# A transformer block, a GRU and two further layers on eight cores: the first attention unit reordered, other counts of idle products in the GRU

**Profile.** The page is one execution under the profiler, slowest core; times in us unless marked ns, Lnnn a source line. Parts: engine busy times, 40 slices in busy tenths (PEclk is TensorE's granted clock), DMA queues, the critical chain, the costliest instruction groups (busy, mean ns, idle before and its releaser), DMA issues.

```text
span 284.2 us, 13360 instructions; the slowest of 8 cores (282.7 to 284.2 us)
## 1 busy us (share of the span) xinstructions
PE 269.3 (95%) x5303; PEld 223.2 (79%) x5303; DVE 225.0 (79%) x1355; ACT 119.6 (42%) x561; POOL 144.0 (51%) x390
## 2 busy tenths in 40 slices
PE   8889999999999898999999899999999999999996
PEld 7666686878888888988887677877878777787785
DVE  4748758767777676456556999999999999999996
ACT  3558445445287454334344524333332333323221
POOL 3649939999442255455531254544443444343342
PEclk9999999999999998699999999999999999999999
DMA  5998999230000000000000000000000000000000
GB/s 126 291 318 241 249 319 323 109 112 2 0 3 2 2 3 2 6 2 5 5 3 2 2 3 5 3 12 3 6 5 2 15 2 3 2 15 3 3 2 13
DMA packets 5438, 15.84 MB, mean 56 GB/s; under 512 B 1024, under 2 KB 1664, under 8 KB 5248
## 3 DMA queue, kind: packets, MB, share of 16 engines
q1 hardware_dynamic: 4816, 14.42, 16.5%
q10 hardware_dynamic: 560, 0.58, 1.0%
HBM read 14.74 MB, written 0.26 MB: 53 GB/s over the span
## 4 chain that ended last, share of the span: by engine, by line
PE 44%; DVE 42%; DMA 6%; issue 4%; ACT 2%; SPq 1%; DVEq 0%
PE ps L447 14%; PE ps L773 8%; DVE ps L1596 6%; PE ps L570 5%; DMA raw<-qkv_w 5%; DVE ps L1601 4%; DVE cubed L1610 4%; DVE th_h L1590 4%; PE ps L931 4%; DVE cubic L1606 3%; PE ps L546 3%; PE ps L782 2%; DVE s_p L1652 1%; DVE s_p L1640 1%; DVE Pp L1666 1%
## 5 line engine op out<-in xcount | busy, mean ns | idle before, releaser
L570 PE MATMUL ps<-idle 128*128 128x128 bf16 x964 | 84.5, 220 | 0.4 <-DVE s_bp L1546 0.2
L931 PEld LDWEIGHTS ps<-th_h,J_h 128*128 128x128 f16 x2048 | 61.8, 96 | 27.0 <-ACT th_h L1193 26.1
L931 PE MATMUL ps<-th_h,J_h 128*128 128x48 f16 (+1 forms) x2048 | 73.6, 176 | 4.8 <-ACT th_h L1193 0.6
L570 PEld LDWEIGHTS ps<-idle 128*128 128x128 bf16 x964 | 57.0, 97 | 1.2 <-DVE s_bp L1546 0.4
L1193 ACT ACTIVATE th_h<-ps 128x16 f16<-128x16 f32 x127 | 23.4, 184 | 81.2 <-DVE ps L1596 81.2
L1610 DVE TENSOR_TENSOR_SCAN cubed<-cubic 128x64 f32<-128x64 f32 x128 | 36.6, 286 | 0.0
L1859 POOL TENSOR_TENSOR V__149<-Pp,Kt 128x64 f32<-128x64 f32 x32 | 10.2, 320 | 48.6 <-DVE Pp L1666 48.6
L773 PE MATMUL ps<-hp,hh_b 128*128 128x32 f16 (+2 forms) x768 | 31.9, 176 | 2.0 <-DVE hp L1496 1.2
L773 PEld LDWEIGHTS ps<-hp,hh_b 128*128 128x128 f16 x768 | 26.1, 97 | 5.3 <-DVE hp L1496 3.6
L1596 DVE SCALAR_TENSOR_TENSOR ps<-ps,cubed 128x16 f32<-128x16 f32 x127 | 23.5, 185 | 1.3 <-PE ps L931 0.2
L1601 DVE SCALAR_TENSOR_TENSOR ps<-ps,cubed 128x16 f32<-128x16 f32 x127 | 23.5, 185 | 0.1
(11 more groups left out here) (270 smaller groups left out, 649.5 us busy)
## 6 DMA issues: line engine op xcount, KB each, us to landing
raw<-qkv_w SPq DMA_DIRECT2D x6, 768.0 KB, 8.9
raw_wo<-out_w SPq DMA_DIRECT2D x4, 512.0 KB, 12.9
raw<-qkv_w SPq DMA_DIRECT2D x3, 512.0 KB, 7.9
f_raw<-ffn_w SPq DMA_DIRECT2D x2, 512.0 KB, 16.3
f_raw<-ffn_w SPq DMA_DIRECT2D x1, 1024.0 KB, 16.2
ada_sb<-ada_w SPq DMA_DIRECT2D x1, 768.0 KB, 11.1
hh<-w_hh SPq DMA_DIRECT2D x1, 768.0 KB, 12.5
ih_raw<-w_ih SPq DMA_DIRECT2D x1, 768.0 KB, 5.2
```

The source lines that it names most:

```text
L570: pe.matmul(ps[:, bank, 512 - P:512], idle[:, :], idle[:, :], start=False, stop=False, skip_group_check=True)
L931: return pe.matmul(copies(bank, c * B, many), J_h[:, w_, kk, c * P:c * P + P], repeated(th_h[:, k % 2, part, kk * B:kk * B + B], many), st ...
```

**Starting point.**

| | before |
| --- | --- |
| time, median of 3 runs | 285.46 us (285.34 to 286.71) |
| the profiled execution's own time | 285.95 us |
| its span on the slowest core (core 6) | 284.2 us, mean granted clock 0.988 |
| spans of the eight cores | 282.7 to 284.2 us |
| TensorE matmul busy | 269.3 us (95%) |
| VectorE busy | 225.0 us (79%) |
| ScalarE busy | 119.6 us (42%) |
| GpSimd busy | 144.0 us (51%) |
| granted clock in the 40 slices | full in all but one, 0.6 in the 17th (about 113.7 to 120.8 us) |
| DMA | busy to about 60 us of the span |

**Reference program.**

```python
x1 = _ln(x) * (1.0 + scale1) + shift1
qkv = (x1 @ qkv_w + qkv_b).reshape(Bc, Tc, 3, H, DH)
q, k, v = (qkv[:, :, 0], qkv[:, :, 1], qkv[:, :, 2])
attn = jnp.einsum('bthd,bshd->bhts', q, k) * scale
attn = jax.nn.softmax(attn, axis=-1)
attn_out = jnp.einsum('bhts,bshd->bthd', attn, v).reshape(Bc, Tc, INNER)
attn_out = attn_out @ out_w + out_b
x = x + gate1 * attn_out
...
def cell(h, x):
    gi = x @ W_ih + b_ih
    gh = h @ W_hh + b_hh
    i_r, i_z, i_n = jnp.split(gi, 3, axis=-1)
    h_r, h_z, h_n = jnp.split(gh, 3, axis=-1)
    r = jax.nn.sigmoid(i_r + h_r)
    z = jax.nn.sigmoid(i_z + h_z)
    n = jnp.tanh(i_n + r * h_n)
    h_new = (1.0 - z) * n + z * h
    return (h_new, h_new)
```

**Modification.** The first unit's query and key weights are split in two parts, heads 0 and 1 first and heads 2 and 3 after them, with semaphores `early_hi` and `early_lo` of their own for the first part. On ScalarE the first unit's queries stand ahead of all copies of the next unit's weights, and the second half of the first unit's values is copied by ScalarE, no more by VectorE. On VectorE the first unit's softmax (normalise and two of the four transposes) stands ahead of the next unit's first key, and `weights_low(1, 2)` stands behind that unit's second key; one other low half moves from GpSimd to VectorE (`second_k`). On GpSimd the split of the second output weights moves one unit later. In the GRU the counts of idle products change: 12 after the first step's products (none before), 7 at the last of the early steps (3 before), 4 in steps with a float32 product (3 before), and 2 at the second place of each later step (1 before).

```diff
@@ -66,6 +66,7 @@
 ADA_ORDER = (SCALE1, SHIFT1, GATE1, SCALE2, SHIFT2, GATE2)
 
 
+TWO_HEADS = (slice(0, 2 * DH), slice(2 * DH, HU * DH))
 SOFT = ("max", "sub", "sum", "recip", "norm", "tr0", "tr1", "tr2", "tr3")
 GRU_PE = ("r", "hn", "z")
 GRU_ACT = ("r", "i_n", "z", "n", "zc")
@@ -87,7 +88,7 @@
 
 COPIES, COPY_AT = 6, 64
 GRU_COPIES, EARLY_COPIES, EARLY_COPY_AT, F32_COPY_AT = 4, 3, 168, 256
-GRU_MORE, GRU_MORE_F32, L2_MORE, RK_MORE, RK_FIRST_MORE = 7, 3, (6, 4, 4, 8, 4, 4), 6, 12
+GRU_FIRST_MORE, GRU_MORE, GRU_MORE_LATE, GRU_MORE_F32, L2_MORE, RK_MORE, RK_FIRST_MORE = 12, 7, 3, 4, (6, 4, 4, 8, 4, 4), 6, 12
 
 EARLY = 10
 GATES = ("r", "z", "n")
...
@@ -393,6 +394,8 @@
                         if u == 2:
 
                             sp.wait_ge(*((first_k, 1) if kc else (first_v, 1)))
+                        if u == 3 and kc:
+                            sp.wait_ge(second_k, 1)
                     sp.dma_start(flat(raw[:, s, kc, :, :]), qkv_w[u, :, kc, :]).then_inc(ld_w[s][kc], 16)
 
             def load_wo(u):
@@ -465,13 +468,16 @@
 
             def project_qk(u, h):
                 s, n = u % 2, HU * u + h
-                if h == 0 and u:
-                    pe.wait_ge(wlo0, 3 * u + 1)
-                    pe.wait_ge(wlo1, 3 * u - 1)
+                if h == 2 and not u:
+                    pe.wait_ge(wlo0, 2)
+                    pe.wait_ge(first_q, 1)
+                    pe.wait_ge(first_k, 1)
                 hs_ = slice(h * DH, h * DH + DH)
                 for t, (banks, ev, v_ev) in enumerate(((QB, q_ev, va_ev), (KB, k_ev, vd_ev))):
 
                     if h == 0 and u:
+                        pe.wait_ge(wlo0, 3 * u + t)
+                        pe.wait_ge(*((second_k, 1) if u == 1 and t else (wlo1, 3 * u - 2 + t)))
                         pe.wait_ge(v_ev, u)
                     elif n >= 2:
                         pe.wait_ge(ev, n - 1)
@@ -483,20 +489,18 @@
 
                 hs_ = slice(0, DH)
                 pe.wait_ge(xhi, 2 * KC)
-                halves = ((QB, 1, first_q), (KB, 2, first_k))
-                for t, (banks, kc0, kc1) in enumerate(halves):
+                for t, banks in enumerate((QB, KB)):
                     to = ps[:, banks[0], 0:TOK]
-                    pe.wait_ge(whi0, t + 1)
-                    pe.wait_ge(first_hi, t + 1)
+                    pe.wait_ge(early_hi, KC * (t + 1))
                     for c in range(KC):
                         pe.matmul(to, W_hi[:, 0, c, t, hs_], x_hi[:, c, :], start=c == 0, stop=False)
                     for c in range(KC):
                         pe.wait_ge(xlo, 2 * c + 2)
                         pe.matmul(to, W_hi[:, 0, c, t, hs_], x_lo[:, c, :], start=False, stop=False)
-                for t, (banks, kc0, kc1) in enumerate(halves):
+                for t, banks in enumerate((QB, KB)):
                     to = ps[:, banks[0], 0:TOK]
                     for c in range(KC):
-                        pe.wait_ge(*((kc1, 1) if c else (wlo0, kc0)))
+                        pe.wait_ge(early_lo, KC * t + c + 1)
                         r = pe.matmul(to, W_lo[:, 0, c, t, hs_], x_hi[:, c, :], start=False, stop=c == KC - 1)
                     r.then_inc(qk_mm, 1)
 
@@ -853,15 +857,14 @@
                     made = late_made(t) // 6
                     bank = LATE_BANK[LATE_GROUPS[made][0] if made < len(LATE_GROUPS) else "z"]
                     if t + 1 < EARLY:
-                        if t:
-                            idle_more(GRU_MORE_F32, bank)
+                        idle_more(*((GRU_MORE_LATE if made < len(LATE_GROUPS) else GRU_MORE, bank) if t else (GRU_FIRST_MORE, LATE_BANK["n"])))
                         continue
                     if t + 1 == EARLY:
                         pe.wait_ge(gi_dn, 2 * KC)
                     for i, (gate, read) in enumerate((("r", "r"), ("z", "zc"))):
                         pe.wait_ge(gru_act, gate_at(t, read))
                         ahead(i, gate, t + 1)
-                        idle_more(1 if i else GRU_MORE_F32 if with_f32(t) else GRU_MORE, bank)
+                        idle_more(2 if i else GRU_MORE_F32 if with_f32(t) else GRU_MORE, bank)
 
             last_blocks = ((last_key_ps, wk_p, KEY_BLOCKS), (proj_ps, wo_p, PROJ_BLOCKS))
 
@@ -1024,20 +1027,25 @@
             act.wait_ge(consts, 1)
             norm(1)
             for third in range(3):
+                if third == 2:
+                    query(0, 0)
                 act.wait_ge(ld_first[third], 16)
-                act.activation(W_hi[:, 0, 0, third, :], raw[:, 0, 0, third, :], ACT.Copy).then_inc(whi0, 1)
-                act.activation(W_hi[:, 0, 1, third, :], raw[:, 0, 1, third, :], ACT.Copy).then_inc(first_hi, 1)
+                if third < 2:
+                    for c in range(KC):
+                        act.activation(W_hi[:, 0, c, third, TWO_HEADS[0]], raw[:, 0, c, third, TWO_HEADS[0]], ACT.Copy).then_inc(early_hi, 1)
+                own = TWO_HEADS[1] if third < 2 else slice(0, HU * DH)
+                for c in range(KC):
+                    act.activation(W_hi[:, 0, c, third, own], raw[:, 0, c, third, own], ACT.Copy).then_inc(first_hi if c else whi0, 1)
                 if third == 0:
                     for c in range(KC):
                         for i in range(2):
                             high(c, i, (mod_pool, 5 + i) if c else (modn, 5 + i))
             for u in range(NU):
                 for h in range(3):
-                    query(u, h)
+                    if u or h:
+                        query(u, h)
                     if u == 0:
-                        if h:
-                            weights_high(1, h - 1)
-                            weights_high1(1, h - 1)
+                        continue
                     elif u + 1 < NU:
                         weights_high(u + 1, h)
                         weights_high1(u + 1, h)
@@ -1060,14 +1068,20 @@
                     out_high(u - 1, 0)
                 query(u, 3)
                 if u == 0:
-                    weights_high(1, 2)
-                    weights_high1(1, 2)
+                    for third in range(3):
+                        weights_high(1, third)
+                    for third in range(2):
+                        weights_high1(1, third)
                 if u:
                     out_high(u - 1, 1)
                 value(u)
                 if u:
                     out_high(u - 1, 2)
                 exp(u)
+                if u == 0:
+                    act.wait_ge(v_mm, 2)
+                    act.activation(V[:, 0, 1, :], ps[:, VB[1], :], ACT.Copy).then_inc(vd_ev, 1)
+                    weights_high1(1, 2)
                 if u:
                     out_high(u - 1, 3)
             for h in range(HU):
@@ -1320,26 +1334,40 @@
             for i in range(2):
                 dve.wait_ge(modn, 3 + i)
                 modulate(0, i, SHIFT1, Ad)
-            weights_low(0, 0)
+            def first_low(third, c, part, made, count, done):
+
+                own = TWO_HEADS[part]
+                dve.wait_ge(made, count)
+                TT(W_lo[:, 0, c, third, own], raw[:, 0, c, third, own], W_hi[:, 0, c, third, own], Su).then_inc(done, 1)
+
+            for c in range(KC):
+                first_low(0, c, 0, early_hi, c + 1, early_lo)
             for c in range(KC):
                 for i in range(2):
                     low(2 * c + i + 1, c, i)
-            dve.wait_ge(first_hi, 1)
-            TT(W_lo[:, 0, 1, 0, :], raw[:, 0, 1, 0, :], W_hi[:, 0, 1, 0, :], Su).then_inc(first_q, 1)
-            weights_low(0, 1)
-            dve.wait_ge(first_hi, 2)
-            TT(W_lo[:, 0, 1, 1, :], raw[:, 0, 1, 1, :], W_hi[:, 0, 1, 1, :], Su).then_inc(first_k, 1)
+            for c in range(KC):
+                first_low(1, c, 0, early_hi, KC + c + 1, early_lo)
+            for third, last in enumerate((first_q, first_k)):
+                first_low(third, 0, 1, whi0, third + 1, wlo0)
+                first_low(third, 1, 1, first_hi, third + 1, last)
 
             for u in range(NU):
                 if u:
                     soft_sum(u - 1)
+                if u == 1:
+                    soft_norm(0)
+                    soft_turn(0, range(2))
                 key(u, 0)
-                if u:
+                if u == 1:
+                    soft_turn(0, range(2, BT))
+                elif u:
                     soft_norm(u - 1)
                     if u in ADA_UNIT:
                         ada_add(ADA_UNIT[u])
                 key(u, 1)
-                if u:
+                if u == 1:
+                    weights_low(1, 2)
+                elif u:
                     soft_turn(u - 1, range(BT))
                 key(u, 2)
                 if u == NU - 1:
@@ -1362,11 +1390,14 @@
                 if u:
                     out_low(u - 1, 1)
                 soft_a(u)
+                if u == 0:
+                    dve.wait_ge(whi1, 2)
```

(15 more changed lines are left out.)

**Predicted.** TensorE, busy for 95% of the span, was taken as the bound, so only waits or low-clock time could be won: 285.46 - 0.8 (attention) - 0.4 (GRU clock) = 284.3 us, 8 times in 10 between 283.0 and 285.7 us.

**Effect.** Run time stayed within half a per cent, up by 0.43%.

The changed kernel took 287.39 us (median of 16 runs, 285.63 to 294.93), the kernel before 286.02 us in the same comparison (16 runs). The ratio is 1.0043, with a 95% interval of 1.0026 to 1.0060: slower, by 0.3 to 0.6%.

A forecast was written before the change was run, and what follows sets the result against it.

The forecast's parts named there:

- the starting value: Whole kernel: the time of 285.46 us from which the prediction subtracted its expected gains.
- attention would win 0.8 us on the slowest core: Attention, slowest core: 0.9 us and 0.4 us of TensorE waits go, 0.5 us come back, leaving 0.8 us won.
- the wait for a query: Attention, slowest core: scores wait 0.9 us for a query behind a weights copy on ScalarE; the query now stands ahead.
- the two waits for the transposes: Attention, slowest core: two TensorE waits of 0.4 us; the first unit's should go, the second is left.
- The split of the first weights by pairs of heads: Attention's first projections: they start little earlier by pairs of heads, counted as nothing.
- ScalarE's later copies: Attention: the next projection waits for the next unit's copies, made later and in one row, and the values; 0.5 us back.
- the way to the other side: GRU and attention's end: longer steps and late loads outweigh the 0.8 us won, about 286.3 us; slower given 0.08.
- longer GRU steps: GRU, adverse case only: each of 22 later steps grows by one idle product, 1.3 us in all.
- the splits in VectorE's chain: Behind attention, adverse case only: loads slip by 3 us and take GpSimd's splits into VectorE's chain.
- one more idle product fits into a GRU step: GRU, plain step: an idle product takes about 0.06 us, 0.09 us are free, so a step doesn't grow.
- half of a low clock's 0.8 us: GRU: the low clock accounts for 0.8 us between cores 6 and 1; half, 0.4 us, counted as won.

**Why the prediction was wrong.**

**The main cause.** The forecast was 284.3 us, between 283.0 and 285.7; measured were 287.39 us against 286.02 before. One of VectorE's low halves of unit 1's weights was moved behind the softmax of unit 0, and the buffer of unit 3's load is free only when it is made. That load was issued 1.8 to 4.0 us later, and the output weights' load behind it 0.3 to 3.2 us later. On four of eight cores GpSimd got these weights 1.4 to 3.5 us later and ended its row of splits at 75.6 to 76.6 us instead of 73.0 to 74.2 us. Its last split then lay over VectorE's adds of attention's result: 1.60 us for a pair instead of 0.48. TensorE stood empty for 1.1 us and worked on at 1.2 GHz, 7.66 us for a stretch of 5.14 us. With this low half put back alone the kernel took 285.79 us, against 286.14 for the kernel before beside it, and no core stalled; with this move alone in the kernel before it took 289.87 us and six of eight cores stalled. Of the 3.1 us between forecast and measurement 0.6 us are the starting value: the prediction counted from 285.46 us, and the kernel before took 286.02 us in the comparison.

**That attention would win 0.8 us on the slowest core.** Half of the mechanism was right: the wait for a query went, and so did one of the two waits for the transposes. The first product with the transposed softmax came 1.2 us earlier in the mean of the cores (29.0 to 27.8 us), more than was counted. The split of the first weights by pairs of heads, which the prediction gave nothing, has a part in it: unit 0's further projections start 1.5 to 2.0 us behind the first product instead of 2.3 to 2.8 us. (The query's wait, which the prediction read as 0.9 us on its core and 0.2 to 0.5 us or none on the others, was 0.6 and 0.7 us on two of them.) But by the end of attention only 0.5 us were left in the mean (73.67 to 73.13 us): 1.3 us on the four cores without a stall, nothing on the stalled ones. The prediction gave back 0.5 us for ScalarE's later copies; it had no term for GpSimd's splits, which now lay beside VectorE's normalising of the softmax. That operation took up to 1.41 us instead of 0.42, and the stretch from the transposed softmax to the adds 46.3 to 46.6 us on the stalled cores instead of 45.5. The two go together from core to core; no run moved these splits by themselves. And the gain hangs on the very move that brings the loss: with the low half put back the scores of unit 1 waited 1.4 us for their key, attention ended where it did before, and all the rest of the change was worth 0.35 us, inside its interval.

**The step that failed.** The prediction knew that the next loads hang on the moved low half, and wrote of the chain to GpSimd's splits and VectorE only as the way to the other side. The sum took nothing for it, and a slower kernel got a chance of 0.08. It was no tail case: in the kernel before, GpSimd's last split ended 0.8 to 0.9 us ahead of the adds on all eight cores, so the 1.4 to 3.4 us by which it came later on the stalled cores could not fit. The time given to that other side, 286.3 us, was short as well. Its terms (285.46, 1.3 us for longer GRU steps, 0.8 us won) leave 0.3 us for the splits in VectorE's chain; they cost 1.1 us of waiting and 2.5 us more by the clock behind it. The longer GRU steps did not come.

**That one more idle product fits into a GRU step.** Right. With the new counts of idle products alone the GRU took 54.7 to 54.8 us on all cores, no more than the 54.8 us of the core that had full clock before.

**That half of a low clock's 0.8 us would be won in the GRU.** The low clock went on every core. On the core that the prediction read it had cost 0.7 us, on another 1.2 us (55.98 against 54.79). In the metric, with the counts alone, it was 0.15 us, with an interval from 0.28% faster to 0.04% slower. The slowest core has other reasons too: in the profiled execution of that run it kept full clock and still spanned 284.1 us; its attention had ended at 75.0 us, that of the others at 73.6 to 74.1 us.

**The range.** The change could make some cores much faster and others slower, and only the slowest counts. Over the runs (25 of the kernel before, taken on another occasion, and 15 of the changed one), the median of all cores' spans fell from 283.5 to 283.0 us, while that of the slowest rose from 284.4 to 285.6 us.

**The port.** That VectorE's adds wait for GpSimd's split is what the runs show: 1.60 us with the split over them, 0.48 us without it on every core once the split was moved behind the layer norm, and then the stall turned up at later VectorE operations with two inputs in SBUF (0.82 and 0.89 us instead of 0.42 and 0.48). The Trainium skill, page "SBUF — State Buffer", section "Who interferes with whom", says that a VectorE instruction with two inputs in SBUF contends with a GpSimd instruction that reads SBUF, while one with at most one SBUF input does not, unless it runs in a mode that uses two ports. The trace agrees on both: the operation ahead of each pair of adds, which takes one tensor from PSUM and one from SBUF, took 0.6 us a pair with and without GpSimd's split beside it.

**What stays open.** Why GpSimd gets its output weights at 38.8 us on one core and at 43.3 us on another is not settled: the load was issued 1.7 us later there, and the rest is the transfer's own time, which no run here took apart. From issue to landing it took 12.5 to 13.0 us on the four stalled cores and 9.7 to 11.1 us on the others; before, 10.5 to 12.2 us. Nor is it settled why a wait of 1.1 us brought the low clock on four of four cores of one run and on three of six of another.

**What to carry to other kernels.**

When a producer moves, follow what its buffer lets go: here a subtraction of 1.13 us set when a load was issued, and some 45 us later the consumers behind that load met another engine. Ask of an engine that looks half idle (GpSimd at 51%) when its last piece ends beside the critical chain, not how busy it is, and look at what it meets on the way. And price a wait of TensorE with the clock that may follow it, on the slowest of the cores, which gets the worst draw of every chance.

**What the runs showed of the hardware.**

- A wait of TensorE of 1.1 us ahead of short products was followed by 1.2 GHz for 3 to 7 us in some cases (0.7 to 2.5 us lost) and by none in others; filling the wait with idle products kept 2.4 GHz on all three stalled cores.
- Two VectorE adds of 128x128 float32 from SBUF took 0.48 us alone and 1.60 us under GpSimd's subtraction of 1.83 us; two operations with one input from PSUM took 0.60 or 0.61 us in both cases. A VectorE multiplication of 128x256 float32 with both inputs in SBUF took 0.42 us alone and up to 1.5 us beside GpSimd's work.
- Moving GpSimd's split out of one VectorE stage put it over another: the feed-forward stage grew from 11.18 to 12.46 us.
- The load of 512 KB of output weights took 9.7 to 13.0 us from issue to landing on the eight cores of one execution.
